# A causal mask added by TensorE into PSUM instead of by VectorE in its row maximum

## The diff under test

Before, GpSimd laid a tile of 384 zeros and the 128 mask columns in SBUF, and VectorE added it to the scores and took the maximum in one instruction (`tensor_tensor_reduce`). Now the diagonal step has a second matmul: the identity times the mask tile, 128 columns, accumulated into the last 128 of the slot's columns. VectorE takes a plain `tensor_reduce` over the same columns, and the tile, its wait and its two GpSimd instructions are gone.

```diff
@@ Heads.__init__ @@
-        if causal:
-            self.future = chip.f32_parts[:, 0:CH]
-            self.masked = chip.XN[:, :, :].rearrange("p (s i) n -> p s (i n)", s=NC)
-            self.future_set = sig.claim("future_masked", 2)
@@ Heads.gpsimd @@
-        if self.causal:
-            for stored in self.prepared.stored[0:2]:
-                e.wait_ge(*stored[1])
-            e.memset(self.future[:, 0:CH - P], 0.0).then_inc(self.future_set.sem, 1)
-            e.tensor_copy(self.future[:, CH - P:CH], c.MQB[:, :]).then_inc(self.future_set.sem, 1)
@@ Heads.tensor @@
-                w = (qt + 1) * P if self.causal and kc == q else CH
+                diag = self.causal and kc == q
+                w = (qt + 1) * P if diag else CH
                 ins = e.matmul(bank[:, 0:w], QR[half(par), q, 2 * g + pp, qt * P:(qt + 1) * P],
-                               KT[half(par), kc, 2 * g + pp, 0:w], start=True, stop=True)
+                               KT[half(par), kc, 2 * g + pp, 0:w], start=True, stop=not diag)
+                if diag:
+                    ins = e.matmul(bank[:, w - P:w], c.IDB[:, :], c.MQB[:, :], start=False, stop=True)
                 ins.then_inc(self.filled.sem, 1)
@@ Heads.vector @@
-        if self.causal:
-            e.wait_ge(*self.future_set[-1])
...
                 g, q = plan.units[u]
+                w = (qt + 1) * P if self.causal and kc == q else CH
                 at = (2 * pp + par) * TPC + qt
-                top, bank = c.pm[:, u % 2, at, kc:kc + 1], self.slot_bank(slot)
                 e.wait_ge(*self.filled[slot])
-                if self.causal and kc == q:
-                    w = (qt + 1) * P
-                    e.tensor_tensor_reduce(self.masked[:, slot % 3, 0:w], bank[:, 0:w], self.future[:, CH - w:CH], 1.0, NEG, ALU.add,
-                                           ALU.max, top).then_inc(self.emptied_v.sem, 1)
-                else:
-                    e.tensor_reduce(top, bank, AX, ALU.max).then_inc(self.emptied_v.sem, 1)
+                e.tensor_reduce(c.pm[:, u % 2, at, kc:kc + 1], self.slot_bank(slot)[:, 0:w], AX,
+                                ALU.max).then_inc(self.emptied_v.sem, 1)
```

## The computation

```python
def _L3_attn_ref(x, Wq, bq, Wk, bk, Wv, bv, Wo, bo):
    B, T, C = x.shape
    H = N_HEADS                                     # 16
    D = C // H                                      # 8
    q = (x @ Wq.T + bq).reshape(B, T, H, D)
    k = (x @ Wk.T + bk).reshape(B, T, H, D)
    v = (x @ Wv.T + bv).reshape(B, T, H, D)
    sin, cos = build_rope_cache(T, D)
    q = apply_rope(q, sin, cos)
    k = apply_rope(k, sin, cos)
    scores = jnp.einsum('bqhd,bkhd->bhqk', q, k) / math.sqrt(D)
    causal = jnp.tril(jnp.ones((T, T), dtype=bool))
    scores = jnp.where(causal[None, None], scores, -jnp.inf)
    probs = jax.nn.softmax(scores, axis=-1)
    out = jnp.einsum('bhqk,bkhd->bqhd', probs, v).reshape(B, T, C)
    return out @ Wo.T + bo
```

## The kernel as it stood

| | |
|---|---|
| median of 3 runs | 4025.21 us |
| lowest and highest | 4016.81 and 4026.49 us |
| the profiled execution | 4016.81 us |
| its span | 4014.9 us |
| PE (TensorE matmul) busy | 3552.6 us, 88% of the span |
| DVE (VectorE) busy | 3083.7 us, 77% |
| ACT (ScalarE) busy | 2272.8 us, 57% |
| POOL (GpSimd) busy | 139.3 us, 3% |
| mean granted TensorE clock | 0.918 of full speed |
| causal attention | about 2583 to 3040 us of the span |

### Profiler output for the unedited kernel

One profiled execution on the slowest core, in us unless ns is written; L12 is line 12 of the kernel. 1 busy time (PEld: TensorE's weight loads), 2 busy tenths in 40 slices (PEclk: granted clock), 3 DMA queues, 4 the chain that ended last, 5 costly groups with the idle time before them and its releaser, 6 DMA issues.

```text
span 4014.9 us, 71724 instructions
## 1 busy us (share of the span) xinstructions
PE 3552.6 (88%) x29020; PEld 1436.6 (36%) x29020; DVE 3083.7 (77%) x6696; ACT 2272.8 (57%) x2630; POOL 139.3 (3%) x373
## 2 busy tenths in 40 slices
PE   5989889779999996799999988499997899999886
PEld 3756756522222223122222254222223122222362
DVE  5255535689999964899999656797985999999547
ACT  2222232228888882288888822158574388888721
POOL 0000000110000000000000000200000000000000
PEclk8889889869999998699999989689998799999988
DMA  0010520130000001300000000400002200000000
GB/s 29 2 51 1 115 43 1 27 95 2 2 2 2 2 2 50 95 2 2 2 2 2 2 22 0 116 2 2 2 2 55 62 2 2 2 2 2 23 1 11
DMA packets 32731, 84.55 MB, mean 21 GB/s; under 512 B 10096, under 2 KB 25232, under 8 KB 26000
## 3 DMA queue, kind: packets, MB, share of 16 engines
q1 hardware_dynamic: 32256, 78.17, 7.2%
q10 hardware_dynamic: 144, 1.79, 0.1%
HBM read 65.24 MB, written 14.70 MB: 20 GB/s over the span
## 4 chain that ended last, share of the span: by engine, by line
DVE 51%; PE 40%; ACT 4%; issue 2%; DMA 2%; SPq 1%; POOL 0%; ACTq 0%; DVEq 0%; POOLq 0%
DVE pm L1887 42%; PE ps L1821 7%; PE ps L1788 4%; PE ps L949 3%; PE ps L952 3%; PE ps L2111 3%; PE ps L2087 3%; PE ps L1028 3%; PE ps L1806 3%; ACT arena L1846 2%; PE ps L1477 1%; PE ps L1212 1%; PE ps L748 1%; DVE XN L293 1%; DVE stat L283 1%
## 5 line engine op out<-in xcount | busy, mean ns | idle before, releaser
L1887 DVE TENSOR_REDUCE pm<-ps 128x1 f32<-128x512 f32 x3456 | 2100.1, 681 | 72.3 <-PE ps L1788 67.4
L1846 ACT ACTIVATE arena<-ps 128x1024 f32<-128x1024 f32 (+3 forms) x1856 | 1852.2, 1002 | 481.0 <-PE ps L1806 342.7
L1788 PE MATMUL ps<-arena 64*128 64x512 bf16 (+2 forms) x3712 | 1297.3, 398 | 36.9 <-DVE pm L1887 20.5
L1821 PE MATMUL ps<-arena,VA 128*16 128x256 f32 (+1 forms) x14592 | 1141.3, 385 | 44.0 <-ACT EV L1866 25.5
L1806 PE MATMUL ps<-arena 64*128 64x512 bf16 (+1 forms) x3712 | 1054.2, 380 | 22.5 <-DMA arena<-m_dram 21.1
L1788 PEld LDWEIGHTS ps<-arena 64*128 64x128 bf16 x3712 | 331.1, 93 | 1106.8 <-DVE pm L1887 892.3
L1821 PEld LDWEIGHTS ps<-arena,VA 128*16 128x16 f32 x14592 | 240.8, 94 | 533.2 <-ACT arena L1846 421.4
L1806 PEld LDWEIGHTS ps<-arena 64*128 64x128 bf16 x3712 | 196.1, 94 | 121.1 <-issue 83.4
L968 ACT ACTIVATE EV<-ps 128x512 f32<-128x512 f32 x128 | 76.3, 598 | 203.6 <-PE ps L949 203.6
L980 DVE TENSOR_TENSOR arena<-EV,ps 128x512 f32<-128x512 f32 x128 | 87.9, 687 | 125.5 <-PE ps L952 120.9
L949 PE MATMUL ps<-XNT,arena 128*128 128x512 f32 x304 | 161.3, 613 | 2.3 <-DVE arena L1255 1.5
(11 more groups left out here) (272 smaller groups left out, 2674.8 us busy)
## 6 DMA issues: line engine op xcount, KB each, us to landing
arena<-parts_dram SPq DMA_DIRECT2D x192, 128.0 KB, 2.9
parts_dram<-parts SPq DMA_DIRECT2D x32, 384.0 KB, 2.9
arena<-k_dram SPq DMA_DIRECT2D x20, 528.0 KB, 10.9
arena<-in_pad SPq DMA_DIRECT2D x16, 512.0 KB, 8.1
parts<-k_dram SPq DMA_DIRECT2D x8, 528.0 KB, 6.3
arena<-in_w SPq DMA_DIRECT2D x4, 1024.0 KB, 6.4
early<-in_late SPq DMA_DIRECT2D x1, 2184.5 KB, 8.3
VA<-k_dram SPq DMA_DIRECT2D x4, 528.0 KB, 7.0
```

Of the source, the lines that this page charges most:

```text
L1788: ins = e.matmul(bank[:, 0:w], QR[half(par), q, 2 * g + pp, qt * P:(qt + 1) * P], KT[half(par), kc, 2 * g + pp, 0:w], start=True, stop=True)
L1821: ins = e.matmul(c.bank(4)[32 * hh:32 * hh + VW, a:b], c.VA[:, j, GH * g + hh, :], self.PB[:, (first + hh) % self.PBS, a:b], start=j == 0 ...
L1846: e.activation(self.PB[:, s:s + 2, offs[0]:CH], c.bank(t % 4, 2).rearrange("p (a t) -> p a t", a=2)[:, :, offs[0]:CH], ACT.Exp, scale=self ...
L1887: e.tensor_reduce(top, bank, AX, ALU.max).then_inc(self.emptied_v.sem, 1)
```

## Timing with the edit

New time over old: 1.007, so slower.

The changed kernel took 4051.14 us (median of 4 runs, 4043.87 to 4054.38), the kernel before 4023.58 us beside it (median of 4, 4016.81 to 4026.49): 27.6 us slower, ratio 1.007 with a 95% interval of 1.0054 to 1.0087. The profiled execution took 4049.78 us; its span is 4047.9 us, 33.0 us over the span of before.

What follows compares the result with a forecast made beforehand. TensorE (418 us busy) and VectorE (362 us) were both taken as close to full in the causal attention's 457 us. +17 us for TensorE less 3 us gave +14 us, 4039 us, range 4022 to 4060 us.

Steps and rivals of the forecast that it cites:

- TensorE's price per mask: Causal attention, TensorE: 256 more matmuls with weight loads at 0.11 us each, 28 us more.
- the mask would part overlapping matmuls: TensorE: a mask matmul between two 64-row matmuls that could overlap can be dearer; no size given.
- The share that counts: Causal attention: 60% of TensorE's added 28 us is on the path, 17 us; elsewhere TensorE has some slack.
- VectorE's gain: Causal attention: about 0.01 us per diagonal instruction, 2.6 us, and the GpSimd tile's wait; counted together as 3 us saved.
- one wait for the GpSimd tile: Start of the causal attention: the tile was waited for once, giving at most 2 us.
- The strongest way to the other side: Accumulator read holds VectorE, masks hide in TensorE's slack: 21 us off, near 4004 us; faster by over 0.3%: 0.06.

## Afterwards

### Why the prediction had the direction right and the size at half

**The main cause of the measured 27.6 us.** A mask matmul of 128 rows stands between matmuls in tiles of 64 rows. Each change between the shapes costs TensorE about 0.10 us, besides the mask's own 0.06 us: a maximum's matmul of 512 columns is followed by a matmul of its own shape in the same half after 0.22 us, by the mask after 0.31 to 0.32 us; the mask is followed by one of its own shape after 0.067 us, by another after 0.16 us. Ahead of the product with the values, where a change of shape stood before as well, only one change is new, and a mask cost 0.163 us. Between a maximum's matmul and the scores of the second pass both are new, and the matmuls of the two 64-row halves, which started 4 ns apart before, can no longer run side by side; there a mask cost about 0.27 us, where nothing hid it. In all the masks added 43.8 us to TensorE's busy time, 0.171 us for each of the 256 masks, of which 30 us showed in the length of the causal attention (468.2 to 498.0 us). The proof is a kernel with a mask matmul of 64 rows in place of 128, in the same half of the array as the matmul ahead of it: 4026.04 against 4022.16 us of the kernel before, ratio 1.0013 (1.0003 to 1.0022), where the changed kernel has 1.007. It has the same number of matmuls, columns and weight loads, so none of these is the main cause. Its only other difference, a smaller scale in the exponential, was also in the kernel with the reduce alone, at ratio 1.0001. The timeline agrees: idle time ahead of the mask's weight loads 50.0 us with 128 rows, 1.1 us with 64. How the 0.27 us divides between the two changes of shape and the lost overlap, and how much of a change is the mask's weight load that no longer runs ahead, no run separates.

The Trainium skill, page "TensorEngine Tiling (Array Packing)", section "Key Properties", states that changing the tiling mode, not just the tile, drains TensorE, and that different tiles can run in parallel. This case's traces agree on both: 0.16 us from the start of the mask to that of a matmul of another shape, 0.067 us to one of its own, and 0.004 us between the starts of matmuls of the two halves.

**TensorE's price per mask: the mis-sized term.** The prediction took 0.11 us each, as half of the 0.21 us that a pair of mask matmuls of the second pass held the engine, "the change between 64-row and 128-row tiles included", and came to 28 us. But the two of a pair share one change of shape, and a lone mask pays for its own. In the trace of before the two of a pair start 0.066 us apart and the next matmul 0.15 us behind the second, so the half of the pair is a mean of a cheap matmul and a dear one. A lone mask's price is the dear one, 0.16 us, ahead of the values, and about 0.27 us between matmuls that ran side by side; by the busy time it was 0.171 us in the mean, 43.8 us in all. That the mask would part overlapping matmuls was named as something that could make it dearer, and was given no number.

**The share that counts: nearly right.** The prediction estimated 60%; it was 30 of 43.8 us, 68%. It isn't an even share: in 9 of the attention's 16 units of work, where TensorE was nearly always busy, 160 masks cost 25.5 us, 0.16 us each in the mean; in the first two units, where 56 of them run and TensorE had been idle for 13.4 of the first 25 us, it was 0.4 us in all. No row of before gave the 60%; that it came near is partly luck.

**VectorE's gain: small, as said, and in the end none.** 3 us were counted, for 0.01 us per instruction and one wait for the GpSimd tile. The distances did shrink, by 8 to 9 ns at every width, but with the plain reduce put in alone and no mask matmul the kernel took 4022.88 us, ratio 1.0001 (0.9991 to 1.0011). The 2.3 us that the distances give for 256 instructions would lie inside that interval too, so the run tells only that the gain is at most about 4 us.

**The strongest way to the other side fell.** It was that the accumulator read of 0.08 us holds VectorE up where it binds, 21 us off the time, near 4004 us. The old instructions start 0.206 us apart at 128 columns with the read in between, the plain reduce 0.198 us apart; and taking the old instruction away alone gave nothing that could be measured. Keeping it and adding only the mask matmul gave 4059.27 us, ratio 1.0085 (1.0068 to 1.0102), the full loss. The Trainium skill, page "VectorE: DVE Perf Modes", section "Two Vector instructions with no wait between them", states that an operation with an accumulator output is two instructions, the main one and an accumulator read; the trace agrees, as each of the 256 has such a read, and a second row in the profile added at most 9 ns to the distance between starts.

**The sum.** 0.6 x 28 - 3 = 14 us was forecast, half of the 27.6 us by which the medians differ; the wide range of 4022 to 4060 us, more than the forecast, is what took in the 4051 us. With the measured terms, 0.68 x 43.8 - 0 = 30 us, which is the lengthening of the stage in the trace. All three terms were off to the same side, and the price per mask did most of it: 0.6 x 43.8 - 3 would have been 23 us.

**What stays open.** A mask matmul of 16 columns in place of 128 took 4054.08 us, no less than the full one, though in the 9 units where TensorE was full it cost 19.5 us against 25.5. The middle of the stage gave that back at half the clock: it stood there for 54.6 us, against 13.7 us with the full mask. Whether the edit caused it is not settled; the full mask together with VectorE's old instruction also had 44.4 us of it.

### What to carry to other kernels

Price an extra matmul by what stands beside it: where neighbours use tiles of 64 rows, one matmul of 128 rows can cost a change of shape on both sides and the overlap of the halves, and a mean over a batch of such matmuls hides that. If a small term must be accumulated among 64-row matmuls, try it with 64 rows in the same half, or put several behind one change of shape. Here the 64-row mask priced the change only: it masked 64 of each tile's 128 queries, and what a complete mask in that form would cost was not measured. And before work is moved from VectorE to TensorE, read from the distance between starts what the instruction really costs there: the row of an accumulator read in the profile need not be time.

### What the runs showed of the hardware

- A matmul of 16 columns between other shapes still held TensorE 0.113 to 0.116 us, against 0.16 us with 128 columns: two thirds of a lone mask's distance are no columns. Between 128-row matmuls of the same shape it was 0.040 us.
- A weight load for 64 rows ran ahead of its matmul: with the mask of 64 rows it started at 2705.76 us, 0.01 us behind the start of the maximum's matmul in the same half, and its own matmul at 2705.93. The load for 128 rows started only with its own matmul, at 2709.49 us, 0.27 us behind the maximum's.
- The change from 128 rows by 128 columns to 128 rows by 16 columns (the values) costs the same 0.16 us as that to 64 rows, though the height is the same.
- In the middle of the stage the granted clock fell from 2.4 to 1.2 GHz in each of the six profiled executions, for 13.7 us in all in the kernel before and in the changed one, and for 27.3 to 54.6 us in the four others. In the changed kernel TensorE had been busy 4.24 of 5 us, with waits for VectorE's row maxima, in the stretch before the fall:

```profile
2860.00:2865.00 5.00, 4.24 (x36) 1.42 (x28) 4.62 (x11) 2.60 (x5) 1.08 (x5) 1.00 0.00 0
2865.00:2870.00 5.00, 4.79 (x25) 1.19 (x24) 3.18 (x6) 1.25 (x3) 0.00 (x0) 0.54 0.02 5
```

In the kernel that had only VectorE's half, 9 of the attention's 16 units together took 0.2 us less than before, but units 7 to 9, counted from 0, took 67.9 us against 61.7 us, with the clock at half for 37.5 us against 13.7. Single executions with the same work on TensorE can differ by 6 us in this way, so small differences in one trace must be read in the units around it.
